# A transformer block on one core: banks and order of the attention steps

## Chip, cores and metric

One core of one Trainium2 chip runs the whole block in one launch. The metric is the device time of one execution in microseconds (us); the time given for a kernel is the median of its runs.

## What is computed

Eight sequences of 256 tokens and 288 features go through one transformer block whose norms and gates are driven by a condition vector; 16 heads of 18 features each, and an MLP of 1152. All inputs are fp32. Cut to what matters:

```python
mod = jax.nn.swish(c) @ w_mod + b_mod
sh_msa, sc_msa, g_msa, sh_mlp, sc_mlp, g_mlp = jnp.split(mod, 6, axis=1)
xn = _ln(x) * (1 + sc_msa[:, None, :]) + sh_msa[:, None, :]
qkv = (xn @ w_qkv + b_qkv).reshape(B, N, 3, NH, HD).transpose(2, 0, 3, 1, 4)
q, k, v = _ln(qkv[0], g_q), _ln(qkv[1], g_k), qkv[2]
attn = softmax(einsum('bhqd,bhkd->bhqk', q, k) * HD ** -0.5)
o = einsum('bhqk,bhkd->bhqd', attn, v)
x = x + g_msa[:, None, :] * (o @ w_proj + b_proj)      # heads joined again
xn2 = _ln(x) * (1 + sc_mlp[:, None, :]) + sh_mlp[:, None, :]
x = x + g_mlp[:, None, :] * (gelu(xn2 @ w1 + b1) @ w2 + b2)
```

## The kernel before

One sequence is one pass, numbered `p` = 0 to 7. Weights are split once into a high and a low part and stay on the chip. The order of each engine is written out by hand, and engines wait for each other by counting semaphores. Pass 0 also prepares weights (its order stands in the engines' preludes). `body` is pass 1 (with `older` false, since no MLP output of an earlier sequence is due yet), passes 2 to 5 (one loop, all alike) and pass 6; pass 7 has an order of its own. Within pass `p` the MLP of sequence `p - 1` and the first steps of sequence `p + 1` are woven in.

PSUM has eight banks of 512 fp32 columns. The steps of the attention of pass `p`, in PE's order:

- `scores(p, u)` (L604), called S0 to S7 here: the scores of two heads against all keys, 4 matmuls into a pair of banks. S0 goes to banks 2 and 3, S1 to 4 and 5, then 2/3 and 0/1 in turn. Exponentials of one pair are one ACT operation of 1024 columns, `exp(p, u)` (L1003), into `prob`, whose four slots are reused.
- `values(p, g)` (L623), V0 to V3: four heads, true fp32, 16 matmul records on column strips of 32; V0 and V2 write bank 4, V1 and V3 bank 5, 256 columns each. `attn_read(p, g)` (L1343) on DVE copies each to `attn`.
- `ln_transpose(0, p + 1, j)` (L561), T0, T1 and T2: the normalised x of the next sequence transposed into banks 6, 7 and 6 by `ln_place` (L219). T0 and T1 are 4 transposes, T2 is 2. On DVE `modulate(p + 1, j)` (L1208) reads each twice, and `split_x` (L1230) makes its low part. All of T2, its modulate and its split are needed before `qkv(p + 1, 0, ...)`.
- `down(p - 2, 4)`, the last step of an older MLP, 6 matmuls right behind S1 in passes 2 to 7 (called D). DVE then gates its output (`gate_y`, L1398), which frees banks 0 and 1; S3 waits for that (`s_yg`).
- `attn_transpose(p)` (L703), when all four groups are in `attn`.

Before the change PE's order in `attention` (L711) is T0 T1 S2 S3 V0 S4 T2 S5 V1 S6 S7 V2, then a third of qkv, V3 and the next third, and the attention's transposes. Each of S2 and S4 to S7 waits for the exponential that frees its pair of banks; V2 and V3 wait for the reads of V0 and V1. DVE's order puts the reads between modulate, split and one-time work: in pass 0 the low parts of w_proj and the first of w1 (`low_full`, `low_tail`, `low_w1`), in pass 1 three parts of w2 (`low_w2`, L1463), and in pass 1 also the norm of the first sequence's attention output (`normalise(1, 0, x2)`), whose transposes (`ln_transpose(1, 0, j)`) stand on PE between V2 and qkv.

A branch for large scores (`needs_shift`, L749) is not taken in the profile: S0 and S1 stand ahead of D, as in its `Else`.

Of the kernel before, what the change touches and what calls it, by code (L numbers as in the profile page):

```python
# [38 lines left out]
TILES = SEQ // P  # L39
# [25 lines left out]
def dit_block(nc, x, condT, w_mod, b_mod, w_qkv, b_qkv, g_q, g_k, w_proj, b_proj, w1, b1, w2, b2,  # L65
# [4 lines left out]
    with ExitStack() as ctx:  # L70
# [140 lines left out]
        def score_bank(u):  # L211

            return 4 if u == 1 else 2 if u % 2 == 0 else 0
# [5 lines left out]
        def ln_place(which, n, j):  # L219

            if is_int(n, 0):
                return ((6, 0), (7, 0), (6, SEQ))[j]
            return (((4, 2, 5) if is_last(n) else (4, 5, 3)) if which else (6, 7, 6))[j], 0
# [281 lines left out]
        def _(pe):  # L505
# [98 lines left out]
            def scores(p, u):  # L604

                if u % 4 == 0:
                    pe.wait_ge(s_kT, 4 * p + 3 + u // 4)
                if u == 0:
                    pe.wait_ge(s_qT, 3 * p + 3)
                if u == 4:  # L610
                    pe.wait_ge(s_qlast, p + 1)
                if u == 2 or u >= 4:
                    pe.wait_ge(s_exp, UNITS * p + u - 1)
                two = score_bank(u)
                for kt in range(TILES):
                    for j in range(2):
                        rows = slice(HALF * j, HALF * j + SROWS)
                        last = nc.tensor.matmul(psum[:, two + j, kt * SEQ:(kt + 1) * SEQ],  # L618
                                                kT[rows, u, kt * P:(kt + 1) * P], qT[rows, u, :],
                                                start=True, stop=True)  # L620
                last.then_inc(s_score, 1)

            def values(p, g):  # L623

                pe.wait_ge(s_exp, UNITS * p + 2 * g + 2)
                if g >= 2:
                    pe.wait_ge(s_attn, GROUPS * p + g - 1)
                for kt in range(TILES):
                    for c in range(4):
                        u, j = 2 * g + c // 2, c % 2  # L630
                        last = nc.tensor.matmul(  # L631
                            psum[32 * c:32 * c + 32, 4 + g % 2, 0:SEQ], v_ext[:, kt, 4 * g + c, :],
                            prob[:, u % 4, j * 2 * SEQ + kt * SEQ:j * 2 * SEQ + (kt + 1) * SEQ],
                            start=(kt == 0), stop=(kt == TILES - 1))
                last.then_inc(s_pv, 1)
# [75 lines left out]
            def attention(p, older):  # L711

                ln_transpose(0, p + 1, 0)
                ln_transpose(0, p + 1, 1)
                for g in range(GROUPS):
                    if g < GROUPS - 1:
                        scores(p, 2 * g + 2)
                        if g == 1:
                            pe.wait_ge(s_xv[0], 3 * p + 4)
                            ln_transpose(0, p + 1, 2)  # L720
                        if g == 0 and older:
                            pe.wait_ge(s_yg, (p - 1) * TILES)
                        scores(p, 2 * g + 3)
                    if g == GROUPS - 1:
                        pe.wait_ge(s_xv[0], 3 * p + 6)
                        pe.wait_ge(s_exp, UNITS * p + UNITS - 1)
                        if is_int(p, 1):
                            for j in range(3):
                                ln_transpose(1, 0, j)
                        qkv(p + 1, 0, (2,))  # L730
                    values(p, g)
# [201 lines left out]
        def _(act):  # L933
# [69 lines left out]
            def exp(p, u):  # L1003
# [4 lines left out]
                                     psum[:, score_bank(u):score_bank(u) + 2, :], ACT.Exp).then_inc(s_exp, 1)  # L1008
# [162 lines left out]
        def _(dve):  # L1171
# [36 lines left out]
            def modulate(n, j):  # L1208
# [3 lines left out]
                dve.wait_ge(s_zT[0], 3 * n + j + 1)  # L1212
# [130 lines left out]
            def attn_read(p, g):  # L1343
                dve.wait_ge(s_pv, GROUPS * p + g + 1)
                dve.wait_ge(s_oT, p * TILES)
                nc.vector.tensor_copy(attn[:, g, :], psum[:, 4 + g % 2, 0:SEQ]).then_inc(s_attn, 1)
# [190 lines left out]
            attn_read(0, 0)  # L1537
            split_x(0, 1, 0)
            split_x(0, 1, 1)
            modulate(1, 2)  # L1540
            split_x(0, 1, 2)
            attn_read(0, 1)
# [7 lines left out]
            attn_read(0, 2)  # L1550
            low_w1(0)
            attn_read(0, 3)
# [25 lines left out]
            def body(p, further, older):  # L1578
# [11 lines left out]
                attn_read(p, 0)  # L1590
                split_x(0, p + 1, 0)
                split_x(0, p + 1, 1)
                modulate(p + 1, 2)
                if not older:
                    low_w2(1)
                attn_read(p, 1)
                split_x(0, p + 1, 2)
                if older:
                    finish_y(p - 2)
                    round_x2(p - 1)  # L1600
                else:
                    dve.wait_ge(s_zT[0], 9)
                    normalise(1, 0, x2)
                attn_read(p, 2)
                if older:
                    hand_on(p - 1)
                    split_x2(p - 1)
                else:
                    low_w2(2)
                attn_read(p, 3)  # L1610
                if not older:
# [43 lines left out]
            attn_read(LAST, 0)  # L1655
            finish_y(m - 1)
            attn_read(LAST, 1)
            hand_on(m)
            attn_read(LAST, 2)
            attn_read(LAST, 3)  # L1660
# [52 lines left out]
```

## Time and profile before

| What | us |
|---|---|
| median of 3 runs (347.44 to 349.02) | 347.45 |
| the profiled execution's own time | 347.06 |
| its span in the trace | 345.3 |
| PE busy in the span | 323.4 |
| DVE busy | 266.2 |
| ACT busy | 208.5 |

A row of a timeline gives the start and length in us, the engine, the line of the kernel, the operation and the tiles; equal neighbours are merged (x4 is four of them, and they overlap in the pipeline). What stands in brackets is how long the engine was idle before it, and what released it. PE is the matmul stream and PEld its weight loads. The chain that ended last is followed back from the last instruction; in it overlapping matmuls are told as the time by which each lengthens the chain.

### The profile page before, as it was taken

The numbers are of one execution on the slowest core, as the hardware profiler recorded it, in microseconds if no ns is written. First come the engines' busy times: TensorE is split into PE (matmuls) and PEld (weight loads), VectorE is DVE, ScalarE is ACT, GpSimd is POOL, SyncE is SP. The second block draws the span as 40 slices with busy tenths as digits, with TensorE's granted clock in tenths as the row PEclk, the third lists the DMA queues.
The fourth block names the chain that finished last, engine by engine and source line by source line (L and its number), as shares of the span: only waits on it lengthen the run. The fifth ranks groups of instructions, "written<-read, shape, count | busy, mean of one in ns | idle before, by whom it ended". The sixth has DMA issues, their size and how long they took to land.

```text
span 345.3 us, 8254 instructions
## 1 busy us (share of the span) xinstructions
PE 323.4 (94%) x2806; PEld 279.6 (81%) x2806; DVE 266.2 (77%) x751; ACT 208.5 (60%) x351; POOL 64.0 (19%) x155
## 2 busy tenths in 40 slices
PE   8986798768999999999999999999999999999995
PEld 7666357745899689977999699969996899779995
DVE  3988288798988888978897988888888887647343
ACT  1746375646376838594757656683769376974432
POOL 7002000100063004500270007100630053001000
PEclk9998889869999999999999999999999999999999
DMA  7991101100100310031002100030101001000010
GB/s 243 275 313 41 38 11 43 27 27 2 17 2 2 106 36 3 0 100 39 0 0 79 58 0 0 10 105 22 51 0 20 34 8 48 19 35 2 2 51 34
DMA packets 13163, 16.43 MB, mean 48 GB/s; under 512 B 1556, under 2 KB 11850, under 8 KB 13136
## 3 DMA queue, kind: packets, MB, share of 16 engines
q1 hardware_dynamic: 12830, 15.41, 15.4%
q10 hardware_dynamic: 306, 0.67, 0.7%
q8 instruction: 16, 0.26, 0.3%
q14 instruction: 11, 0.09, 0.1%
HBM read 13.69 MB, written 2.38 MB: 47 GB/s over the span
## 4 chain that ended last, share of the span: by engine, by line
PE 75%; DVE 12%; issue 5%; ACT 3%; DMA 2%; POOL 1%; DVEq 0%; SPq 0%; ACTq 0%
PE psum L303 29%; PE psum L682 16%; PE psum L631 9%; PE psum L618 6%; PE psum L599 6%; PE psum L567 3%; PE psum L515 2%; PE psum L707 2%; DMA x_ln<-in_x 2%; PE psum L645 1%; PE psum L541 1%; DVE w_lo L1453 1%; DVE arena L1392 1%; ACT qk_stack L977 1%; DVE qk_sum L1253 1%
## 5 line engine op out<-in xcount | busy, mean ns | idle before, releaser
L1007 ACT ACTIVATE arena<-psum 128x1024 f32<-128x1024 f32 x64 | 61.8, 1024 | 13.3 <-PE psum L618 13.0
L1032 ACT ACTIVATE arena<-psum 128x512 f32<-128x512 f32 (+1 forms) x40 | 22.1, 553 | 46.9 <-PE psum L303 45.4
L682 PE MATMUL psum<-w_hi,hid_hi 128*128 128x288 f32 x144 | 44.4, 308 | 0.0
L469 POOL TENSOR_TENSOR arena<-arena,gain 128x288 f32<-128x288 f32 x16 | 12.2, 761 | 172.8 <-DVE arena L1308 172.8
L682 PE MATMUL psum<-w_hi,hid_lo 128*128 128x288 f32 x144 | 42.4, 295 | 0.0
L682 PE MATMUL psum<-w_lo,hid_hi 128*128 128x288 f32 x144 | 42.4, 295 | 0.0
L1388 DVE TENSOR_TENSOR hid_lo<-arena,hid_hi 128x512 fp32r<-128x512 f32 (+1 forms) x40 | 25.8, 644 | 20.2 <-ACT hid_hi L1032 20.1
L631 PE MATMUL psum<-arena,v_ext 128*32 128x256 f32 x512 | 36.0, 401 | 0.0
L618 PEld LDWEIGHTS psum<-qT,kT 55*128 55x128 f32 x256 | 19.4, 194 | 17.5 <-issue 12.3
L618 PE MATMUL psum<-qT,kT 55*128 55x256 f32 x256 | 29.5, 332 | 4.2 <-issue 2.2
L599 PE MATMUL psum<-ident_r,qk_stack 128*128 128x128 f32 x256 | 27.0, 254 | 4.6 <-DVE qk_stack L1319 4.1
L599 PEld LDWEIGHTS psum<-ident_r,qk_stack 128*128 128x128 f32 x256 | 25.5, 145 | 5.4 <-issue 3.4
L303 PE MATMUL psum<-xs_hi_mlp,w_hi 128*128 128x256 f32 x144 | 29.7, 287 | 0.0
L956 ACT ACTIVATE arena<-psum 128x576 f32<-128x576 f32 x16 | 10.3, 651 | 32.0 <-PE psum L303 28.6
L303 PE MATMUL psum<-xs_lo_mlp,w_hi 128*128 128x256 f32 x144 | 28.9, 282 | 0.0
L303 PE MATMUL psum<-xs_hi_mlp,w_lo 128*128 128x256 f32 x144 | 28.6, 280 | 0.0
L682 PEld LDWEIGHTS psum<-w_hi,hid_hi 128*128 128x128 f32 x144 | 27.1, 188 | 0.8
L682 PEld LDWEIGHTS psum<-w_lo,hid_hi 128*128 128x128 f32 x144 | 27.1, 188 | 0.0
L682 PEld LDWEIGHTS psum<-w_hi,hid_lo 128*128 128x128 f32 x144 | 27.1, 188 | 0.0
L303 PEld LDWEIGHTS psum<-xs_hi_mlp,w_hi 128*128 128x128 f32 x144 | 22.5, 189 | 0.7 <-issue 0.4
L631 PEld LDWEIGHTS psum<-arena,v_ext 128*32 128x32 f32 x512 | 13.7, 112 | 10.8 <-issue 1.8
L1032 ACT ACTIVATE hid_hi<-psum 128x512 fp32r<-128x512 f32 (+1 forms) x40 | 22.0, 550 | 0.0
(159 smaller groups left out, 796.8 us busy)
## 6 DMA issues: line engine op xcount, KB each, us to landing
x_ln<-in_x SPq DMA_DIRECT2D x8, 288.0 KB, 2.9
arena<-in_x SPq DMA_DIRECT2D x8, 288.0 KB, 2.9
out<-arena SPq DMA_DIRECT2D x7, 288.0 KB, 2.2
arena<-in_w SPq DMA_DIRECT2D x1, 1296.0 KB
arena<-in_w SPq DMA_DIRECT2D x1, 1152.0 KB
arena<-gate_scratch SPq DMA_DIRECT2D x8, 144.0 KB, 3.5
gate<-gate_scratch SPq DMA_DIRECT2D x8, 144.0 KB, 3.0
arena<-in_w_qkv SPq DMA_DIRECT2D x2, 432.0 KB, 6.4
```

Of the source, the lines that this page charges most:

```text
L303: last = nc.tensor.matmul(dst, lhsT, rhs, start=(n == 0), stop=(n == len(terms) - 1))
L469: nc.gpsimd.tensor_tensor(q_gained[:, t, :].rearrange("p (h d) -> p h d", d=HD), qk_norm[:, t, 0:H].rearrange("p (h d) -> p h d", d=HD), g ...
L515: last = nc.tensor.matmul(dst, silu[0:rows, k, :], raw[0:rows, k, i * H:(i + 1) * H], start=(k == 0), stop=(k == 2))
L567: last = nc.tensor.transpose(psum[0:rows, bank, at + t * P:at + (t + 1) * P], z[:, t, j * P:j * P + rows], ident[:, :])
L599: last = nc.tensor.transpose(psum[:, stack_bank(q, n) + c, k * P:(k + 1) * P].bitcast(F32R), qk_stack[:, t, c, 2 * u:2 * u + 2, :].rearran ...
L618: last = nc.tensor.matmul(psum[:, two + j, kt * SEQ:(kt + 1) * SEQ], kT[rows, u, kt * P:(kt + 1) * P], qT[rows, u, :], start=True, stop=True)
L631: last = nc.tensor.matmul(psum[32 * c:32 * c + 32, 4 + g % 2, 0:SEQ], v_ext[:, kt, 4 * g + c, :], prob[:, u % 4, j * 2 * SEQ + kt * SEQ:j ...
L682: last = nc.tensor.matmul(dst, a[:, slot, tok], w[:, f, :], start=False, stop=(f == FT - 1 and n == 2))
L956: nc.scalar.activation(squares[:, t, :].rearrange("p (c n) -> p c n", c=2), psum[:, 3 * t:3 * t + 2, 0:H], ACT.Square).then_inc(s_sq, 1)
L1007: nc.scalar.activation(prob[:, u % 4, :].rearrange("p (c n) -> p c n", c=2), psum[:, score_bank(u):score_bank(u) + 2, :], ACT.Exp).then_in ...
L1032: last = nc.scalar.activation(dst[:, slot, 0:n], psum[:, hidden_bank(m, i), 0:n], ACT.Gelu_apprx_tanh)
L1388: nc.vector.tensor_tensor(hid_lo[:, slot, 0:n], hidden[:, slot, 0:n], hid_hi[:, slot, 0:n], ALU.subtract).then_inc(s_hs, 1)
```

## The change

PE's order of passes 0 to 6 becomes S2 S3, T0 T1, V0, S4 S5, V1, T2, S6 S7, V2 and then as before. The scores use three pairs of banks: S0 to S7 go to 2/3, 4/5, 6/7, 2/3, 0/1, 6/7, 2/3 and 0/1. T0, T1 and T2 go to the two halves of bank 5, so they wait for the second exponential, which frees that bank. V0 to V3 go to the two halves of bank 4. DVE reads two of them in one operation of 512 columns, after V1 and after V3. In DVE's order the first such read stands behind the split of x's first two parts and ahead of modulate's third part; the second stands behind `hand_on` in passes 2 to 6, behind the low part of w1 in pass 0, and behind all of w2's low parts in pass 1. Pass 7 keeps its order and its places. The diff, cut to its core:

```diff
@@ score and values places @@
-        def score_bank(u):
-            return 4 if u == 1 else 2 if u % 2 == 0 else 0
+        def score_bank(p, u):
+            if is_last(p):
+                return 4 if u == 1 else 2 if u % 2 == 0 else 0
+            return (2, 4, 6, 2, 0, 6, 2, 0)[u]
+
+        def values_place(p, g):
+            return (4 + g % 2, 0) if is_last(p) else (4, g % 2 * SEQ)
@@ ln_place @@
-            return (((4, 2, 5) if is_last(n) else (4, 5, 3)) if which else (6, 7, 6))[j], 0
+            if which:
+                return ((4, 2, 5) if is_last(n) else (4, 5, 3))[j], 0
+            return 5, (0, SEQ, 0)[j]
@@ scores, on PE @@
-                if u == 2 or u >= 4:
-                    pe.wait_ge(s_exp, UNITS * p + u - 1)
-                two = score_bank(u)
+                if is_last(p):
+                    if u == 2 or u >= 4:
+                        pe.wait_ge(s_exp, UNITS * p + u - 1)
+                elif u == 3 or u >= 5:
+                    pe.wait_ge(s_exp, UNITS * p + u - 2)
+                two = score_bank(p, u)
@@ values, on PE @@
-                if g >= 2:
+                if is_last(p) and g >= 2:
                     pe.wait_ge(s_attn, GROUPS * p + g - 1)
+                elif g == 2:
+                    pe.wait_ge(s_attn, GROUPS * p + 2)
+                bank, at = values_place(p, g)
...
-                            psum[32 * c:32 * c + 32, 4 + g % 2, 0:SEQ], v_ext[:, kt, 4 * g + c, :],
+                            psum[32 * c:32 * c + 32, bank, at:at + SEQ], v_ext[:, kt, 4 * g + c, :],
@@ attention, on PE @@
+                scores(p, 2)
+                scores(p, 3)
+                pe.wait_ge(s_exp, UNITS * p + 2)
                 ln_transpose(0, p + 1, 0)
                 ln_transpose(0, p + 1, 1)
-                for g in range(GROUPS):
-                    if g < GROUPS - 1:
-                        scores(p, 2 * g + 2)
-                        if g == 1:
-                            pe.wait_ge(s_xv[0], 3 * p + 4)
-                            ln_transpose(0, p + 1, 2)
-                        if g == 0 and older:
-                            pe.wait_ge(s_yg, (p - 1) * TILES)
-                        scores(p, 2 * g + 3)
-                    if g == GROUPS - 1:
-                        pe.wait_ge(s_xv[0], 3 * p + 6)
-                        pe.wait_ge(s_exp, UNITS * p + UNITS - 1)
-                        if is_int(p, 1):
-                            for j in range(3):
-                                ln_transpose(1, 0, j)
-                        qkv(p + 1, 0, (2,))
-                    values(p, g)
+                values(p, 0)
+                if older:
+                    pe.wait_ge(s_yg, (p - 1) * TILES)
+                scores(p, 4)
+                scores(p, 5)
+                values(p, 1)
+                pe.wait_ge(s_xv[0], 3 * p + 5)
+                ln_transpose(0, p + 1, 2)
+                scores(p, 6)
+                scores(p, 7)
+                values(p, 2)
+                pe.wait_ge(s_xv[0], 3 * p + 6)
+                pe.wait_ge(s_exp, UNITS * p + UNITS - 1)
+                if is_int(p, 1):
+                    for j in range(3):
+                        ln_transpose(1, 0, j)
+                qkv(p + 1, 0, (2,))
+                values(p, 3)
                 qkv(p + 1, 0, (0,))
@@ modulate, on DVE @@
-                dve.wait_ge(s_zT[0], 3 * n + j + 1)
+                dve.wait_ge(s_zT[0], 3 * n + max(j + 1, 2))
@@ attn_read, on DVE @@
-            def attn_read(p, g):
-                dve.wait_ge(s_pv, GROUPS * p + g + 1)
+            def attn_read(p, h):
+                dve.wait_ge(s_pv, GROUPS * p + 2 * h + 2)
                 dve.wait_ge(s_oT, p * TILES)
-                nc.vector.tensor_copy(attn[:, g, :], psum[:, 4 + g % 2, 0:SEQ]).then_inc(s_attn, 1)
+                nc.vector.tensor_copy(attn[:, 2 * h:2 * h + 2, :],
+                                      psum[:, 4, :].rearrange("p (g n) -> p g n", g=2)).then_inc(s_attn, 2)
@@ DVE order, pass 0 @@
             modulate(1, 1)
-            attn_read(0, 0)
             split_x(0, 1, 0)
             split_x(0, 1, 1)
+            attn_read(0, 0)
             modulate(1, 2)
             split_x(0, 1, 2)
-            attn_read(0, 1)
...
             low_tail(W_PROJ).then_inc(s_wproj, 1)
-            attn_read(0, 2)
             low_w1(0)
-            attn_read(0, 3)
+            attn_read(0, 1)
@@ DVE order, passes 1 to 6 @@
-                attn_read(p, 0)
                 split_x(0, p + 1, 0)
                 split_x(0, p + 1, 1)
+                attn_read(p, 0)
                 modulate(p + 1, 2)
-                if not older:
-                    low_w2(1)
-                attn_read(p, 1)
                 split_x(0, p + 1, 2)
                 if older:
                     finish_y(p - 2)
                     round_x2(p - 1)
+                    hand_on(p - 1)
                 else:
+                    low_w2(1)
                     dve.wait_ge(s_zT[0], 9)
                     normalise(1, 0, x2)
-                attn_read(p, 2)
+                    low_w2(2)
+                attn_read(p, 1)
                 if older:
-                    hand_on(p - 1)
                     split_x2(p - 1)
                 else:
-                    low_w2(2)
-                attn_read(p, 3)
-                if not older:
                     hand_on(0)
                     round_x2(0)
                     split_x2(0)
```

## Rows read from the trace of the kernel before

**Rows 1.** The page's first part: busy us, share of the span, instructions

```profile
PE 323.4 (94%) x2806; PEld 279.6 (81%) x2806; DVE 266.2 (77%) x751; ACT 208.5 (60%) x351; POOL 64.0 (19%) x155
```

**Rows 2.** Busy by pass: length, PE, PEld, DVE, ACT, POOL; then granted clock, DMA, GB/s

```profile
186.85:223.38 36.53, 36.30 (x336) 32.25 (x335) 31.14 (x91) 24.10 (x41) 8.48 (x20) 1.00 0.10 32
...
39.80:71.46 31.66, 26.79 (x229) 21.02 (x230) 25.31 (x75) 20.86 (x34) 2.68 (x4) 0.89 0.15 40
...
71.46:113.67 42.21, 38.48 (x335) 33.16 (x335) 37.05 (x101) 25.30 (x42) 9.51 (x22) 0.92 0.03 5
```

**Rows 3.** Chain that ended last, in pass 3: start us, us, what

```profile
187.52 1.00 PE psum L682 x6
...
189.61 0.50 PE psum L618 x4
...
190.12 1.00 PE psum L631 x16
...
194.17 1.00 PE psum L631 x16
```

**Rows 4.** Timeline of pass 3: start us, us, instruction [idle before <-releaser]

```profile
187.52 3.84 ACT L1007 ACTIVATE arena<-psum 128x1024 f32<-128x1024 f32 x4 [0.17 <-PE psum L618]
...
189.61 0.50 PE L618 MATMUL psum<-qT,kT 55*128 55x256 f32 x4 [0.23 <-DVE arena L1392]
...
191.05 0.30 PEld L618 LDWEIGHTS psum<-qT,kT 55*128 55x128 f32 x4 [0.41 <-issue]
...
193.86 0.41 DVE L1241 TENSOR_TENSOR xs_tail_qkv<-xv_qkv,xs_tail_qkv 32x256 fp32r<-32x256 f32 x1
...
198.88 0.26 DVE L1352 RECIPROCAL o_recip<-psum 128x16 f32<-128x16 f32 x1 [0.94 <-PE psum L707]
```

**Rows 5.** Timeline of pass 1

```profile
74.16 1.11 PE L567 MATMUL psum<-ident,z 128*128 128x128 f32 x4 [1.97 <-DVE kT L1329]
...
75.68 0.54 DVE L1218 TENSOR_SCALAR xv_qkv<-psum,mod_cur_qkv 128x256 f32<-128x256 f32 x1 [0.23 <-issue]
...
77.49 1.05 DVE L1466 TENSOR_TENSOR w_lo<-arena,w_hi 128x864 fp32r<-128x864 f32 x1
...
78.79 0.75 DVE L1238 TENSOR_TENSOR xs_lo_qkv<-xv_qkv,xs_hi_qkv 128x256 fp32r<-128x256 f32 x2
...
83.75 0.85 PE L567 MATMUL psum<-ident,z 128*128 128x128 f32 x6 [1.13 <-DVE z L1203]
...
86.60 0.42 DVE L1346 COPY arena<-psum 128x256 f32<-128x256 f32 x1 [1.34 <-PE psum L631]
```

**Rows 6.** One line's times on DVE: the read of values, the read of transposed k

```profile
L1346 DVE COPY arena<-psum x32: 410/424/426, 44.4 to 307.5; 128x256 f32<-128x256 f32 x32
...
L1329 DVE CAST kT<-psum x30: 678/682/692, 31.4 to 296.4; 128x512 fp32r<-128x512 f32 x30
```

**Rows 7.** Timeline of pass 0

```profile
40.40 3.77 ACT L1007 ACTIVATE arena<-psum 128x1024 f32<-128x1024 f32 x4 [2.09 <-PE psum L618]
...
40.53 0.66 PE L567 MATMUL psum<-ident,z 128*128 128x128 f32 x4
...
41.08 0.54 DVE L1218 TENSOR_SCALAR xv_qkv<-psum,mod_cur_qkv 128x256 f32<-128x256 f32 x1 [5.88 <-PE psum L567]
...
42.42 1.93 PE L631 MATMUL psum<-arena,v_ext 128*32 128x256 f32 x16
...
42.44 0.53 DVE L1218 TENSOR_SCALAR xs_hi_qkv<-psum,mod_cur_qkv 128x256 fp32r<-128x256 f32 x1
...
45.59 0.54 DVE L1218 TENSOR_SCALAR xv_qkv<-psum,mod_cur_qkv 96x256 f32<-96x256 f32 x1
...
52.32 1.10 PE L707 MATMUL psum<-ident,arena 128*128 128x128 f32 x8 [0.43 <-DVE arena L1346]
```

**Rows 8.** Busy by stretch of pass 1, columns as in the second group

```profile
73.00:79.00 6.00, 4.84 (x33) 2.79 (x34) 5.67 (x14) 2.88 (x4) 0.82 (x2) 0.50 0.00 0
...
82.00:86.00 4.00, 2.87 (x37) 2.07 (x33) 3.23 (x8) 2.73 (x5) 0.00 (x0) 1.00 0.02 4
```

More of the change, by code:

```diff
@@ L1007, in exp @@
                 nc.scalar.activation(prob[:, u % 4, :].rearrange("p (c n) -> p c n", c=2),
-                                     psum[:, score_bank(u):score_bank(u) + 2, :], ACT.Exp).then_inc(s_exp, 1)
+                                     psum[:, score_bank(p, u):score_bank(p, u) + 2, :], ACT.Exp).then_inc(s_exp, 1)
             def o_read(p, t):
@@ L1341, in hand_on, with last_attn_read @@
                 nc.vector.tensor_copy(x2_prev, x2).then_inc(s_x2c, 1)
-            def attn_read(p, g):
-                dve.wait_ge(s_pv, GROUPS * p + g + 1)
+            def attn_read(p, h):
+                dve.wait_ge(s_pv, GROUPS * p + 2 * h + 2)
                 dve.wait_ge(s_oT, p * TILES)
-                nc.vector.tensor_copy(attn[:, g, :], psum[:, 4 + g % 2, 0:SEQ]).then_inc(s_attn, 1)
+                nc.vector.tensor_copy(attn[:, 2 * h:2 * h + 2, :],
+                                      psum[:, 4, :].rearrange("p (g n) -> p g n", g=2)).then_inc(s_attn, 2)
+            def last_attn_read(g):
+                dve.wait_ge(s_pv, GROUPS * LAST + g + 1)
+                dve.wait_ge(s_oT, LAST * TILES)
+                bank, at = values_place(LAST, g)
+                nc.vector.tensor_copy(attn[:, g, :], psum[:, bank, at:at + SEQ]).then_inc(s_attn, 1)
             def o_normalise(p, t):
@@ L1654, in _ @@
             split_x2(m)
-            attn_read(LAST, 0)
+            last_attn_read(0)
             finish_y(m - 1)
-            attn_read(LAST, 1)
+            last_attn_read(1)
             hand_on(m)
-            attn_read(LAST, 2)
-            attn_read(LAST, 3)
+            last_attn_read(2)
+            last_attn_read(3)
             for t in range(TILES):
```

## Prediction

> **What bounds it now.** I read the busy shares first: PE works 323.4 of 345.3 us [rows 1]. Then the busy times pass by pass [rows 2]. Pass 3 stands for passes 2 to 6: PE is busy 36.30 of 36.53 us there at a granted clock of 1.00, so a new order can win at most the idle 0.23 us a pass. Passes 0 and 1 are unlike that. In pass 0 PE is busy 26.79 of 31.66 us and DVE 25.31, in pass 1 38.48 and 37.05 of 42.21, with mean clocks of 0.89 and 0.92: PE and DVE wait for each other, and one-time weight work fills DVE. Third, the chain through pass 3 [rows 3]: it is PE all along, D at 187.52, S3 at 189.61, V0 at 190.12, V2 at 194.17. Last, the timeline [rows 4]: the 0.23 us is S3's wait for `gate_y`, and four exponentials run from 187.52 in 3.84 us, so the second ends at about 189.5 (an estimate: half of 3.84, and a little for the overlap).
>
> The changed order has fewer waits for scores, but it puts T0 and T1 behind the second exponential, and the first read of values behind V1 instead of V0. So I follow T0, T1, `modulate` and the reads.
>
> **Passes 2 to 6.** D ends at 188.52 [rows 3]. S2 has a free pair and S3 needs only the first exponential; at 0.50 each, S3's own time, they end at 189.5. The second exponential is done at about that time, so the new wait in front of T0 costs 0 to 0.1. T0 and T1 are four transposes; six take 0.85 [rows 5], so 0.57, and V0 starts at 190.1 against 190.12. The wait for `gate_y` is gone, since S4 comes a microsecond after it ends, but the exponential stands in its place: nothing is won. From V0 to V2 the same steps follow, so V2 starts at about 194.2 and ends at 195.2 as now.
>
> What is queued behind the read on DVE matters next. V1 ends at 190.1 plus V0, two scores and V1, 1.0 each: 193.1. A read of 256 columns takes 0.42; 512 columns I price by the copy of transposed k, 0.68 [rows 6]. The read ends at 193.85. Behind it stand the two operations of modulate's third part, 1.0 together (0.54 each, started 0.45 apart [rows 7]), and the 0.41 of the split: x is ready at 195.25, where it now is at 194.27 [rows 4]. PE asks for it at 195.2. A slack of 0.9 is spent and 0 to 0.1 charged. V2 waits for that read too, and has it 0.3 before it starts. The second read comes after V3 as before and is 0.26 longer, hidden by the third of qkv that PE does between V3 and the attention's transposes. `split_x2` moves behind that read; it first fills the 0.94 that DVE idles ahead of L1352 [rows 4], and PE then has three more thirds of qkv before it wants DVE's result. `hand_on` moves ahead, into time in which DVE would wait for V3. Nothing changes in DMA, SP's or POOL's order; POOL's copy of modulation columns waits for the later modulate, and is not wanted before the next pass. Bounds for a pass: -0.2 (the idle time all won) to +0.3 (0.1 at T0, 0.2 if x comes a little later than reckoned). I take 0, as rows on both sides meet within 0.1; five passes, -1.0 to +1.5.
>
> **Pass 0.** No D stands between S1 and the rest. T0 starts at 40.53 now, modulate at 41.08 [rows 7]. With the change PE does S2 at once, waits for the first exponential with S3, then for the second: four take 3.77 from 40.40, so it ends at 42.35. T0 and T1 come at a clock already down (the 16 records of V0 took 1.93 at 42.42, against 1.00 in pass 3 [rows 3, 7]), so I price them by those of pass 1 at that clock, 1.11 [rows 5]: 43.5. V0 costs 1.9: 45.3 with the clock coming back as now; S4, S5 and V1 1.9 more: 47.2. DVE has done modulate and split by 46.3 (43.5, four operations 1.9, the split 0.75 [rows 5]) and waits for V1. The read ends at 47.95, and modulate's third part, at 45.59 now, starts then: 2.35 late. From there to the attention's transposes, at 52.32, is 6.73 us, filled with DVE work that stays, but for three reads of 0.42 that become one of 0.68: 0.6 to 0.7 less. Transposes at 54.0, **+1.6**. They are followed by the last third of qkv, whose result DVE needs at once, so I let all of it pass. Bounds +0.8 (half absorbed by DVE's later waits) to +2.1 (nothing saved by the merged read, and T0 late by another 0.4).
>
> **Pass 1.** PE is late here anyway: T0 starts at 74.16 [rows 5] after a wait for k. Both exponentials are long done, so T0 and T1 are late only by S2 and S3, about 1.1 at the low clock. Modulate starts at 76.45 instead of 75.68: +0.8. Then `low_w2(0)` (1.05) and the split (0.75) make DVE ready at 80.0, but V1 ends at 80.4 only (T1 at 76.4, V0 1.9, S4 and S5 1.1, V1 1.0): +0.5 with the signalling. One read saved gives back 0.16. `normalise`, and with it the transposes at 83.75 for which PE already waited 1.13 [rows 5], come 1.15 late. V3 follows, and the read at 86.60 that DVE idles for: late by that, and 0.26 longer. **+1.3**, bounds +0.6 (half absorbed) to +1.8 (`low_w2(1)`, which now stands ahead of `normalise` without a read between, in full).
>
> **Switches of tile shape.** Between steps of different shapes PEld idles: 0.41 after V0 [rows 4]; yet on the chain V0 lengthens it by 1.00 only, and the next step follows, so I price a switch at 0. Counted from the code, switches stay 11 in passes 2 to 6 and fall from 12 to 10 in passes 0 and 1. If each did cost its 0.41, the sum would be 1.6 lower, 348.7. The Trainium skill (TensorEngine Tiling (Array Packing), Key Properties) says that a change of tiling mode drains TensorE, which would bear that case out; the chain here does not show the charge.
>
> **Sum.** 0 + 1.6 + 1.3 = +2.9. The profiled execution took 347.06 (span 345.3), 0.39 under the median of 347.45: 349.96 for such a one, 350.3 for the median. With all bounds at their ends it would be 347.8 to 352.9. A difference under 0.5%, 1.74 us, can hardly be told from none.
>
> **Rivals.**
> *The clock falls in pass 1.* PE would idle from about 82.6 to 84.9, 2.3 us instead of 1.13. After an idle time of 1.97 ahead of T0 [rows 5] the granted clock stood at 0.50 from 73 to 79 with PE busy 4.84 of 6 us; after the idle 1.13 it stayed at 1.00 [rows 8], the two levels being 1.2 and 2.4 GHz. The new gap is like the first. Work at half clock for as long as that loses half of 4.84, 2.4; a V step alone loses 0.9 (1.93 against 1.00 [rows 3, 7]). That gives 351.2 to 352.7; I say 352.2. Against it: two gaps are few to go by, and some of the loss may fall into PE's waits for DVE. The Trainium skill (TensorE: Matmul & The Clock Gate, Part 1) has the throttled clock as the default, released by activity; the rows agree.
> *The rounds of PE win.* In passes 2 to 6, at S3 and T2: if PE's steps in twos save the 0.23 and also the gaps between T and S, 0.6 a pass in all, 3.0 pays for passes 0 and 1: 347.4, not slower. It decides where V2 starts less than 6.1 us after D, now 6.65. For it: the gaps in PEld; against it: PE's idle time of 0.23 a pass in all.
> *The late vector work is absorbed.* Passes 0 and 1 end no later, as DVE's other waits shrink: 347.5, or 346.0 with 0.3 a pass from the shorter reads. It decides if the transposes of pass 0 start before 52.8. Against it: that DVE chain has hardly a gap.
> *The pairs don't come free.* If S2 finds banks 6 and 7 unread, the order stays as slow as its waits; k and q are read there before D ends, so I give it no chance of its own.
>
> **How the numbers follow.** Forecast 0.50; clock 0.15; PE's rounds 0.13; absorbed 0.12; switches charged in full 0.05; the rest 0.05. The first is slower by over 0.5% except for some 0.04 of it, the second always; the next three are mostly no change, with 0.10 faster. Faster 0.10, same 0.25, slower 0.65. The range leaves out the faster end of the absorbed case and the upper tail of the clock: 346.8 to 352.7; the forecast's own is 348.9 to 351.8.
>
> **What would show it.** Right: in pass 0 modulate starts near 43.5 and the transposes of attention near 54; in pass 1 the six transposes at L567 wait over 2 us; pass 3 stays at 36.5 with a wait for L1007 ahead of L567 in place of L1392's. Wrong: a pass 3 under 36.2, transposes of pass 0 before 52.8, or qkv waiting for L1241 by over 0.3 a pass.

## The result, and the profile after

The changed kernel takes 352.26 us (median; 351.84 to 354.01) against 348.24 (347.44 to 349.23) for the kernel before on the same chip: the ratio is 1.0124, with a 95% interval from 1.0074 to 1.0173, some 4.0 us slower where 2.9 were forecast. The number lies in the range. Its parts do not come out as the prediction split them, and that is what the experiments are about.

Runs of one kernel lie up to 4.6 us apart, the longer ones at a lower mean granted clock (in f2 below, 345.84 us at 0.989 and 350.45 at 0.971). So the measure below is the length of a pass in the profile, from one S0 to the next in the timeline of PE. Lines have moved: L567 is now L574, L1007 is L1024, L1218 is L1235, L1241 is L1258, L1346 is L1363, L1203 is L1220. In the kernels of the experiments some have moved again.

The page's first part of the changed kernel (busy us, share of the span, instructions), answering to [rows 1]:

```profile
PE 322.5 (92%) x2806; PEld 278.7 (79%) x2806; DVE 265.5 (76%) x737; ACT 208.8 (60%) x351; POOL 63.9 (18%) x155
```

Its busy times by pass (columns as in [rows 2]), for passes 0, 1 and 3:

```profile
40.73:72.80 32.07, 25.27 (x230) 19.59 (x230) 24.91 (x73) 20.86 (x34) 2.69 (x4) 0.95 0.14 39
72.80:117.41 44.61, 39.66 (x334) 33.93 (x335) 36.82 (x99) 25.22 (x42) 9.54 (x22) 0.89 0.02 5
191.55:228.34 36.79, 36.12 (x334) 32.09 (x334) 31.09 (x89) 24.18 (x41) 8.43 (x20) 1.00 0.11 32
```

PE is busy 0.9 us less and the span is 5.5 longer: no work was added, PE waits. Pass 1 alone is also busy 1.18 us longer, at a mean clock of 0.89 instead of 0.92 [rows 2]. In pass 3 it works 0.18 us less than before and idles 0.67 instead of 0.23 [rows 2]. The lengths by pass, in us:

```
pass          0      1      2      3      4      5      6    2 to 6
before    31.60  42.14  36.66  36.52  36.52  36.52  36.26   182.48
after     32.07  44.61  37.34  36.80  36.79  36.79  36.43   184.15
change    +0.47  +2.47  +0.68  +0.28  +0.27  +0.27  +0.17    +1.67
```

The other 0.87 us of the 5.5 lie ahead of S0 of pass 0, where no instruction was changed. Next the timeline of pass 3 of the changed kernel, on PE, then ACT and DVE, which answers to [rows 4]:

```profile
192.22 0.40 PE L695 MATMUL psum<-w_hi,hid_hi 128*128 128x288 f32 x1
...
193.21 0.74 PE L628 MATMUL psum<-qT,kT 55*128 55x256 f32 x8
194.34 0.65 PE L574 MATMUL psum<-ident,z 128*128 128x128 f32 x4 [0.39 <-ACT arena L1024]
194.92 1.07 PE L644 MATMUL psum<-arena,v_ext 128*32 128x256 f32 x16
...
198.63 1.07 PE L644 MATMUL psum<-arena,v_ext 128*32 128x256 f32 x16
199.98 0.53 PE L310 MATMUL psum<-w_hi,xs_hi_qkv 128*128 128x288 f32 x2 [0.28 <-DVE xs_tail_qkv L1258]
...
192.27 3.77 ACT L1024 ACTIVATE arena<-psum 128x1024 f32<-128x1024 f32 x4
...
197.89 0.69 DVE L1363 COPY arena<-psum 128x512 f32<-128x512 f32 x1 [0.19 <-PE psum L644]
...
199.51 0.41 DVE L1258 TENSOR_TENSOR xs_tail_qkv<-xv_qkv,xs_tail_qkv 32x256 fp32r<-32x256 f32 x1
```

The wait for `gate_y` [rows 4] is gone, and two waits stand in its place: 0.39 us ahead of T0 for the second exponential, 0.28 ahead of qkv for the split of x. Between V0 and V2 PE gained: 3.71 us instead of 4.05 [rows 3]. Of that 0.19 is S4 and S5, which take 0.67 in a row (195.92 to 196.59) and 0.43 each before; 0.15 is S6 and S7, 0.69 instead of 0.84, most likely as S7 no longer waits for the sixth exponential, which ended at 193.61 before. Counted from D, V0 starts 2.70 after it (2.60 before), V2 6.41 (6.65), and qkv 7.76 (7.65): the gain is spent by then. Another 0.15 goes late in the pass, where the transposes of the stack of k (L606 at 221.43) take 0.95 instead of 0.80. This looks like a third small wait: DVE's read of k, which frees a bank, ends 0.37 after these transposes begin (0.03 in the kernel before), and in pass 2 the same transposes wait 0.29 us for it by the trace.

Pass 0 of the changed kernel, PE and then DVE, answering to [rows 7]:

```profile
43.26 1.12 PE L574 MATMUL psum<-ident,z 128*128 128x128 f32 x4 [0.41 <-ACT arena L1024]
...
54.85 1.09 PE L720 MATMUL psum<-ident,arena 128*128 128x128 f32 x8 [1.20 <-DVE arena L1363]
...
60.10 0.54 PE L658 MATMUL psum<-ident_r,o_split 128*128 128x128 f32 x4 [0.43 <-DVE o_split L1394]
...
64.08 0.50 PE L310 MATMUL psum<-w_hi,o_stack 128*128 128x288 f32 x2 [1.33 <-ACT o_tail L1032]
...
44.48 0.54 DVE L1235 TENSOR_SCALAR xv_qkv<-psum,mod_cur_qkv 128x256 f32<-128x256 f32 x1 [8.84 <-PE psum L574]
...
48.77 0.53 DVE L1235 TENSOR_SCALAR xv_qkv<-psum,mod_cur_qkv 96x256 f32<-96x256 f32 x1
...
52.84 1.36 DVE L1477 TENSOR_TENSOR w_lo<-arena,w_hi 128x1152 fp32r<-128x1152 f32 x1
```

The transposes of attention start 14.12 us after S0, before 12.46 (52.32 [rows 7], with S0 at 39.86): 1.66 late. The projection behind them starts 23.35 after S0, before 21.68: still 1.67 late. Yet the pass is only 0.47 longer. What gave the rest back is in the timeline of the kernel before, at the same projection:

```profile
61.54 0.50 PE L303 MATMUL psum<-w_hi,o_stack 128*128 128x288 f32 x2 [1.34 <-ACT o_tail L1015]
...
63.25 0.68 PE L303 MATMUL psum<-w_lo,o_stack 128*128 128x288 f32 x2
```

There the pairs of matmuls begin at a full clock and end at half (0.68 against 0.43 for the same pair in the changed kernel). The execution profiled before lost its clock in the projection; the one after did not.

Pass 1 of the changed kernel, PE and then DVE, answering to [rows 5]:

```profile
76.65 1.12 PE L574 MATMUL psum<-ident,z 128*128 128x128 f32 x4
...
86.29 0.85 PE L574 MATMUL psum<-ident,z 128*128 128x128 f32 x6 [2.50 <-DVE z L1220]
...
88.41 1.93 PE L644 MATMUL psum<-arena,v_ext 128*32 128x256 f32 x16
...
77.87 0.54 DVE L1235 TENSOR_SCALAR xv_qkv<-psum,mod_cur_qkv 128x256 f32<-128x256 f32 x1 [1.08 <-PE psum L574]
...
83.95 1.06 DVE L1490 TENSOR_TENSOR w_lo<-arena,w_hi 128x864 fp32r<-128x864 f32 x1
...
90.47 0.69 DVE L1363 COPY arena<-psum 128x512 f32<-128x512 f32 x1 [3.01 <-issue]
```

And the stretch of V3 in it, by windows (columns as in [rows 8]):

```profile
88.00:90.00 2.00, 2.00 (x19) 0.73 (x17) 0.00 (x0) 0.64 (x2) 0.00 (x0) 0.50 0.36 68
```

PE waits 2.50 us for `normalise`, and V3 behind it runs at half clock, 1.93 us instead of 1.07. The last read of values starts 17.67 after S0; before it was 15.14 [rows 2, 5].

### The profile page after: what moved, and what is told of

The parts are those of the page before. It is cut to its first block, busy times and chain, and to the rows that moved or that the text cites. A ratio compares the mean times of both kernels' runs of the same rounds, so it can differ in the third digit from the quotient of the medians.

```text
span 350.8 us, 8222 instructions
## 1 busy us (share of the span) xinstructions
PE 322.5 (92%) x2806; PEld 278.7 (79%) x2806; DVE 265.5 (76%) x737; ACT 208.8 (60%) x351; POOL 63.9 (18%) x155
## 4 chain that ended last, share of the span: by engine, by line
PE 46%; issue 13%; DVE 7%; ACT 5%; POOL 3%; ACTq 0%; DVEq 0%; POOLq 0%
PE psum L310 23%; PE psum L695 11%; PE psum L644 5%; PE psum L606 2%; PE psum L628 2%; ACT L1018 1%; PE psum L574 1%; ACT arena L1024 1%; PE psum L658 1%; PE psum L720 1%; ACT arena L966 1%; POOL qk_square L466 1%; DVE xv_qkv L1235 1%; POOL qk_rstd L468 1%; POOL qk_square L462 1%
## 5 line engine op out<-in xcount | busy, mean ns | idle before, releaser
L1024 ACT ACTIVATE arena<-psum 128x1024 f32<-128x1024 f32 x64 | 61.4, 1025 | 13.8 <-PE psum L628 13.0
L644 PE MATMUL psum<-arena,v_ext 128*32 128x256 f32 x512 | 36.9, 408 | 0.0
L606 PE MATMUL psum<-ident_r,qk_stack 128*128 128x128 f32 x256 | 26.8, 250 | 4.9 <-DVE qk_stack L1336 4.1
L628 PE MATMUL psum<-qT,kT 55*128 55x256 f32 x256 | 25.4, 316 | 5.6 <-DVE kT L1346 2.3
L606 PEld LDWEIGHTS psum<-ident_r,qk_stack 128*128 128x128 f32 x256 | 25.1, 143 | 5.8 <-issue 3.5
L628 PEld LDWEIGHTS psum<-qT,kT 55*128 55x128 f32 x256 | 18.3, 195 | 14.2 <-issue 9.1
L994 ACT ACTIVATE qk_stack<-arena 128x576 fp32r<-128x576 f32 x32 | 20.9, 686 | 2.5 <-DVE arena L1325 1.5
```

Of the source, the lines that this page charges most:

```text
L606: last = nc.tensor.transpose(psum[:, stack_bank(q, n) + c, k * P:(k + 1) * P].bitcast(F32R), qk_stack[:, t, c, 2 * u:2 * u + 2, :].rearran ...
L644: last = nc.tensor.matmul(psum[32 * c:32 * c + 32, bank, at:at + SEQ], v_ext[:, kt, 4 * g + c, :], prob[:, u % 4, j * 2 * SEQ + kt * SEQ:j ...
L994: nc.scalar.activation(qk_stack[:, t, c, :, 0:SHIFT].rearrange("p h (r d) -> p h r d", r=3)[:, :, places, :], src.rearrange("p (h o d) -> ...
L1024: nc.scalar.activation(prob[:, u % 4, :].rearrange("p (c n) -> p c n", c=2), psum[:, score_bank(p, u):score_bank(p, u) + 2, :], ACT.Exp).t ...
```

## The experiments

My theory after the comparison: the loss has three parts, DVE's late order in passes 0 and 1, the clock that pass 1 loses behind its longer wait, and two small waits in each of passes 2 to 6. The rival is the prediction's split: passes 2 to 6 are free, and all of it is late vector work in passes 0 and 1.

### e1 and e2: the two halves of the change

e1 keeps order and places of before in passes 0 and 1, e2 in passes 2 to 6. The edit is a predicate that picks the one or the other order in `attention`, in the places and waits, and in DVE's body; here with e1's return (in e2 it is `isinstance(p, int) and p <= 1`), and without the old order itself:

```diff
+        def twos(p):
+            return not (isinstance(p, int) and p <= 1) and not is_last(p)
...
-            if is_last(p):
+            if not twos(p):
                 return 4 if u == 1 else 2 if u % 2 == 0 else 0
             return (2, 4, 6, 2, 0, 6, 2, 0)[u]
```

> Passes 0 and 1 in the order and with the places of before, passes 2 to 6 in the new ones. Theory A (the steady passes pay too: T0 waits 0.39 us for the second exponential and qkv 0.28 us for the late split of x, the scores in twos give 0.34 back): passes 3, 4 and 5 last 36.8 us as in the changed kernel against 36.52 before, pass 2 is 0.3 to 0.7 longer, pass 0 and pass 1 stand at 31.6 and 42.1; the whole is 1.0 to 1.8 us above before. Theory B (the prediction: passes 2 to 6 are free, all of the loss is in passes 0 and 1): passes 3 to 5 at 36.5, the whole within 0.4 us of before.

> The complement: passes 0 and 1 in the new order, passes 2 to 6 as before. Theory A: passes 0 and 1 keep what they lost in the changed kernel (together 2.5 to 3.5 us, of which most in pass 1), passes 3 to 5 return to 36.5, the whole is 2 to 3 us above before and 1.0 to 1.8 below the changed kernel. Theory B: the whole stays within 0.4 us of the changed kernel, 4 above before.

e1 took 349.1 us, 1.0059 of before (1.0037 to 1.0080), and e2 352.24, 1.0133 (1.0102 to 1.0163); before was 347.19 beside them. By windows, e1's passes 0 and 3, then e2's passes 0, 1 and 3:

```profile
40.93:71.51 30.58, 25.36 (x228) 19.50 (x228) 25.32 (x75) 20.97 (x34) 2.69 (x4) 0.94 0.15 40
188.78:225.57 36.79, 36.12 (x335) 32.10 (x334) 31.07 (x89) 24.18 (x41) 8.43 (x20) 1.00 0.11 32
```

```profile
43.30:75.43 32.13, 25.31 (x229) 19.64 (x230) 24.93 (x73) 20.84 (x34) 2.69 (x4) 0.95 0.15 38
75.43:120.00 44.57, 39.68 (x333) 33.93 (x333) 36.81 (x99) 25.19 (x42) 9.51 (x22) 0.89 0.02 5
193.20:229.72 36.52, 36.29 (x334) 32.23 (x333) 31.14 (x91) 24.08 (x41) 8.46 (x20) 1.00 0.11 32
```

The steady passes pay, and with them alone the kernel is slower: passes 2 to 6 last 184.14 in e1 and 182.50 in e2. That falsifies "passes 2 to 6 are free". Four numbers missed. e1 as a whole is 1.9 us over before by the medians, just above the 1.0 to 1.8. Its pass 0, in the old order, lasts 30.58, not 31.6: it is the pass of before with the clock kept in the projection. Its pass 1 lasts 43.15, not 42.1, as V1 and V2 ran at half clock there (1.93 and 1.50 us). And e2 as a whole came out 5 us over before, not 2 to 3: its passes behave as forecast, but its profiled execution reaches S0 of pass 0 only at 43.30, and its six runs spread from 350.09 to 353.53. No edit touches that stretch. The granted clock was 0.66 there from 10 to 20 us and again from 30 to 40, where the profile of before had 1.00 and 0.83; why it fell stays open.

### e3: normalise first in pass 1

```diff
-                    low_w2(1)
                     dve.wait_ge(s_zT[0], 9)
                     normalise(1, 0, x2)
+                    low_w2(1)
                     low_w2(2)
```

> One edit: in pass 1 normalise(1,0) goes ahead of low_w2(1), which takes 1.06 us. Theory A (the late DVE order makes PE idle 2.5 us at the six transposes, and the half clock behind that gap costs as much again): the wait falls to 1.4 us, V3 behind it takes 1.0 to 1.1 us instead of 1.93, pass 1 lasts 42.8 to 43.6 instead of 44.6, the whole is 1.0 to 2 us under the changed kernel. Rival (low_w2(1) is only shifted behind, the last read of attention comes as late, and DVE's sum of work sets the end of pass 1): pass 1 stays within 0.3 of 44.6, the whole within 0.4 of the changed kernel.

The timeline of pass 1 of e3, on PE:

```profile
84.94 0.84 PE L574 MATMUL psum<-ident,z 128*128 128x128 f32 x6 [1.53 <-DVE z L1220]
...
86.65 1.07 PE L644 MATMUL psum<-arena,v_ext 128*32 128x256 f32 x16
```

Pass 1 lasts 42.36, 2.25 less than in the changed kernel and 0.2 more than before. The edit moves `normalise` by 0.97 us (the wait falls from 2.50 to 1.53), and it gains more than twice that, since the clock stays up behind the shorter wait. The whole took 351.14 us, 1.0126 of before (1.0103 to 1.0149). It does not show the 1.0 to 2 us expected: the changed kernel stands at 1.0124 of before, and at 1.0143 when run again (a2 below), all within each other's intervals. The gain is shown in pass 1 of one profile; the runs hold other stretches where the clock differs.

### a2 and e6: the clock in pass 1 by itself

a2 is the changed kernel again. e6 gives PE something to do in the wait, eight fp32 matmuls of 128x128 (`keep_clock`), which are 16 records in the trace:

```diff
                 if is_int(p, 1):
+                    keep_clock(8, 3)
                     for j in range(3):
                         ln_transpose(1, 0, j)
```

> The changed kernel once more, as the measure for the three beside it. Passes 2 to 6 as in its first profile to 0.1 us (37.34, 36.8, 36.8, 36.8, 36.43). If pass 0 gained and lost by the clock alone in the profiles so far, it lasts either about 32.1 us (clock kept in the projection) or about 33.5 (halved there), and nothing between; pass 1 about 44.6. If the spread has another cause, pass 0 lies anywhere.

> The changed kernel with eight small matmuls on data at hand (nothing reads their product) behind V2 of pass 1, in the 2.5 us in which PE waits for the six transposes. Theory A (the half clock behind that wait costs by itself): the six transposes start as late as before, V3 takes 1.0 to 1.1 us instead of 1.93, pass 1 lasts 43.3 to 43.9 instead of 44.6. Rival (behind the wait DVE's chain sets the end, and a faster V3 only waits for it): pass 1 stays at 44.3 to 44.7.

a2 took 352.1 us, 1.0143 of before (1.0107 to 1.0179); its passes last 32.19, 44.53, 37.32, 36.80, 36.80, 36.78 and 36.39. e6 took 351.26, 1.0118 (1.0079 to 1.0158). PE's timeline of pass 1 in e6:

```profile
83.66 2.02 PE L517 MATMUL psum<-ident 128*128 128x128 f32 x16
86.10 0.88 PE L574 MATMUL psum<-ident,z 128*128 128x128 f32 x6 [0.42 <-DVE z L1221]
...
87.84 1.07 PE L644 MATMUL psum<-arena,v_ext 128*32 128x256 f32 x16
```

The six transposes start 13.43 us after S0, as late as in a2 (13.52), but V3 takes 1.07 instead of 1.94, and pass 1 lasts 43.25: 1.28 less for the clock alone. So of the 2.4 that pass 1 lost, the clock is 1.3 and DVE's order 1.1. The whole is 0.84 us under a2 on the same chip, which the intervals do not tell from none.

### e5 and e9: the two waits of the steady passes

e5 exchanges the pairs of S0 and S1, so that T0 and T1 need the first exponential alone, and puts them between S2 and S3. e9 adds that qkv's third waits for the tail of x only at the matmul that reads it.

```diff
-            return (2, 4, 6, 2, 0, 6, 2, 0)[u]
+            return (4, 2, 6, 2, 0, 6, 2, 0)[u]
...
                 scores(p, 2)
-                scores(p, 3)
-                pe.wait_ge(s_exp, UNITS * p + 2)
+                pe.wait_ge(s_exp, UNITS * p + 1)
                 ln_transpose(0, p + 1, 0)
                 ln_transpose(0, p + 1, 1)
+                scores(p, 3)
                 values(p, 0)
```

```diff
             for n, (a, w) in enumerate(terms):
+                if n == len(terms) - 1 and tail_wait is not None:
+                    pe.wait_ge(*tail_wait)
...
-                pe.wait_ge(s_xs[0], 3 * q + 3)
+                pe.wait_ge(s_xs[0], 3 * q + (2 if parts[0] == 2 and t == 0 else 3))
```

> The pairs of banks of S0 and S1 are exchanged, so that T0 and T1 need the first exponential alone; they stand behind S2, and S3 behind them. Theory A (the wait for the second exponential is what the steady passes pay): no wait ahead of T0 in passes 2 to 6, V0 starts 0.3 to 0.45 us sooner after D, passes 3 to 5 last 36.4 to 36.5 instead of 36.8; in pass 0 T0 starts about 0.9 us sooner and the transposes of attention with it; the whole is 2 to 3 us under the changed kernel. Rival (PE's own steps are the bound, and the two more changes of tile shape that this order brings eat the wait): passes 3 to 5 stay at 36.7 to 36.8, the whole within 1 us of the changed kernel.

> As e5 (pairs of S0 and S1 exchanged, T0 and T1 behind the first exponential), and PE waits for the tail of x only ahead of the one matmul of qkv's third that reads it. Theory A (in e5 the late split of x is what is left of the loss): the wait of 0.28 ahead of qkv goes, passes 3 to 5 last 36.25 to 36.35 instead of 36.57, under before's 36.52. Rival (another wait is as late: the seventh exponential, or the second read of values ahead of the transposes): passes 3 to 5 stay above 36.45.

PE's timeline of e5, in pass 0 and then in pass 3:

```profile
63.42 0.82 PE L310 MATMUL psum<-w_hi,o_stack 128*128 128x288 f32 x2 [1.34 <-ACT o_tail L1032]
...
193.51 0.50 PE L628 MATMUL psum<-qT,kT 55*128 55x256 f32 x4
193.94 0.66 PE L574 MATMUL psum<-ident,z 128*128 128x128 f32 x4
194.58 0.51 PE L628 MATMUL psum<-qT,kT 55*128 55x256 f32 x4
```

Passes 3 to 5 of e5 last 36.57, where 36.4 to 36.5 were expected: no wait ahead of T0, V0 sooner, 0.22 of the 0.28 gained. In pass 0 T0 came 0.9 us sooner, but V1 only 0.08, and the transposes of attention did not follow (14.05 us after S0): DVE's first read stands behind V1. Splitting S2 from S3 costs some of it: two scores apart take 0.43 each, in a row 0.67 together, 0.19 less. The whole did not follow (352.41 us, 1.0159, 1.0135 to 1.0183): pass 0 is 33.48, as its projection began at half clock (0.82 for a pair that takes 0.50). e9 took 350.41 us (1.0094, 1.0062 to 1.0125), and its PE timeline has no wait ahead of qkv in pass 3; its window follows:

```profile
196.58 1.07 PE L647 MATMUL psum<-arena,v_ext 128*32 128x256 f32 x16
197.66 0.53 PE L312 MATMUL psum<-w_hi,xs_hi_qkv 128*128 128x288 f32 x2
...
189.71:226.00 36.29, 36.28 (x335) 32.16 (x334) 31.09 (x89) 24.19 (x41) 8.43 (x20) 1.00 0.10 33
```

Passes 3 to 5 last 36.30, 36.29 and 36.29, under before's 36.52. So without the two waits the steady loss of 0.27 is a gain of 0.23 a pass. That gain is the idle time of before, all of it won: PE is busy 36.28 us, as before (36.30 [rows 2]). What S4 and S5 in a row had saved (busy 36.12 in the changed kernel) the split of S2 and S3 takes back (0.19 by the same two lengths). Pass 2 falls to 36.80 only, 0.14 over before; two waits are left in it, 0.16 ahead of S3 for an exponential and 0.26 late in the pass for DVE's read of k. No run takes these away.

### e8: the best of both

e8 takes passes 0 and 1 from before and passes 2 to 6 from e9.

> Passes 0 and 1 in the old order, passes 2 to 6 as in e9. Theory A (the loss of passes 0 and 1 comes from the order of DVE and the clock there, and the steps in twos are worth a little where the waits are taken away): passes 0 and 1 together 72.5 to 74 us as before, passes 2 to 6 together 181.3 to 181.8 against 182.48, the whole 0.5 to 1.3 us under before. Rival (the two do not add): the whole within 0.3 of before or above it.

It took 346.3 us beside 347.43 for before: 0.9968, from 0.9947 to 0.9989. It is some 0.3% faster than before, and passes 0 and 1 together last 72.55, within the forecast. Its pass 3, by windows:

```profile
186.35:222.63 36.28, 36.27 (x334) 32.16 (x333) 31.08 (x89) 24.18 (x41) 8.44 (x20) 1.00 0.11 33
```

PE idles 0.01 us in it, and passes 2 to 6 sum to 181.75 against 182.48.

### b2 and e7: pass 0

b2 is the kernel before, profiled again. e7 takes the changed kernel and moves `low_w1(0)`, which delayed the second read:

```diff
-            low_w1(0)
             attn_read(0, 1)
...
             for t in range(TILES):
                 o_normalise(0, t)
+            low_w1(0)
             qk_variance(1, 0)
```

> The kernel before, profiled once more. If the 1.0 us by which its pass 0 was longer (31.60) than the same order in e1 and e8 (30.58, 30.57) is the clock of that one execution, pass 0 lasts about 30.6 where the clock stays up in the projection, or 31.6 and more where it falls again; passes 1 to 6 as before to 0.15. If it is something of the code, pass 0 lasts 31.6 with the clock up.

> The changed kernel with low_w1(0), 1.36 us of DVE, taken from between the two reads of values in pass 0 and put behind the second normalisation of attention. Theory A (the late read makes the transposes of attention late, and all of that passes to the end of pass 0): the transposes start 12.7 to 13.0 us after S0 instead of 14.1, pass 0 lasts 30.9 to 31.7 at a full clock instead of 32.1. Rival (DVE has no idle time behind, its sum of work sets the end of pass 0): the transposes come as early, pass 0 stays at 32.0 to 32.3.

b2's pass 0 lasts 32.60, longer than the one of the changed kernel, with the clock up in the projection. Neither of the two expected causes is it; PE's timeline shows a third place:

```profile
46.81 1.93 PE L631 MATMUL psum<-arena,v_ext 128*32 128x256 f32 x16
...
49.82 1.93 PE L631 MATMUL psum<-arena,v_ext 128*32 128x256 f32 x16
```

V1 and V2 ran at half clock too, where the first profile of before took 1.07 for each; why the clock fell there in the one execution and not in the other stays open. So the old order's pass 0 has lasted 30.57, 30.58, 31.60 and 32.60 us, by where the clock fell; the new one 32.04 to 32.19 in five profiles (the changed kernel, a2, e2, e3, e6), all with the clock down at T0 and V0 alone. Against e1 and e8, where V1, V2 and the projection ran at full clock as they do in these five, the new order costs 1.5; over the executions seen it costs 0.8 (31.34 against 32.11 in the mean).

e7's timeline on PE:

```profile
53.03 1.09 PE L720 MATMUL psum<-ident,arena 128*128 128x128 f32 x8
...
59.15 0.54 PE L658 MATMUL psum<-ident_r,o_split 128*128 128x128 f32 x4 [1.31 <-DVE o_split L1394]
...
63.12 0.82 PE L310 MATMUL psum<-w_hi,o_stack 128*128 128x288 f32 x2 [1.34 <-ACT o_tail L1032]
```

The transposes come 12.92 us after S0, 1.2 sooner, as theory A had it; but the next step then waits 1.31 instead of 0.43, and the projection starts 23.01 after S0 instead of 23.35. Of the 1.2 only 0.34 are left at the projection: here the rival, DVE's sum of work, is nearer. Then the clock fell in the projection, pass 0 lasted 33.26, and the whole 353.71 (1.0169, 1.0149 to 1.0189).

### f1 and f2: filling the waits

```diff
             o_back(0, 1)
-            keep_clock(2, 2)
+            keep_clock(5, 2)
...
                 first_scores(p, older)
+                if is_int(p, 1):
+                    keep_clock(6, 7)
```

> As e8, with small matmuls on data at hand in two places where PE waits: three more ahead of the projection of pass 0, six behind the first two scores of pass 1. Theory A (the clock that falls in those waits costs by itself): V0 of pass 1 takes 1.07 us instead of 1.93, pass 1 lasts 40.3 to 41.4 instead of 41.98, pass 0 30.6 in every execution; the whole is 1 to 2.5 us under e8, 2 to 3.5 under before. Rival (DVE's chain sets the end of pass 1): V0 is faster, pass 1 stays at 41.7 to 42.1, the whole within 0.6 of e8.

> The kernel before with the same small matmuls in the same two places. Theory A: pass 1 falls as in f1, passes 2 to 6 stay at 36.66, 36.52, 36.52, 36.52 and 36.26, so that f1 stands 1.0 to 1.1 us under it. Rival: as in f1, no gain, within 0.6 of before.

Both theories missed pass 1. f1 took 347.65 us (0.9999, 0.9979 to 1.0018), f2 348.55 (1.0015, 0.9985 to 1.0044): neither is under its unfilled kernel. Passes 2 to 6 came as forecast, and f1 stands 0.9 us under f2 by the medians. f1's pass 0 lasts 32.58, with V1 and V2 at half clock as in b2, and f2's 30.48. PE's timeline of pass 1 in f1, then the same wait and V3 in e8:

```profile
75.28 1.07 PE L654 MATMUL psum<-arena,v_ext 128*32 128x256 f32 x16
...
83.46 0.84 PE L582 MATMUL psum<-ident,z 128*128 128x128 f32 x6 [2.96 <-DVE z L1257]
...
85.78 1.94 PE L654 MATMUL psum<-arena,v_ext 128*32 128x256 f32 x16
...
83.38 0.85 PE L582 MATMUL psum<-ident,z 128*128 128x128 f32 x6 [1.67 <-DVE z L1255]
...
85.09 1.07 PE L654 MATMUL psum<-arena,v_ext 128*32 128x256 f32 x16
```

V0 does take 1.07 instead of 1.59 (e8; 1.93 in the first profile of before), so PE is done sooner; but DVE's `normalise` comes when it came, 12.14 us after S0 (12.13 in e8), the wait grows from 1.67 to 2.96, and the clock falls behind it. Pass 1 lasts 43.43 instead of 41.98, and 43.53 in f2, with the same wait of 2.96. Speed won in front of a wait for DVE was worse than useless here: the wait grew by it, and the clock fell behind it.

## Why the prediction was right or wrong

**The sum** was +2.9 (pass 0 +1.6, pass 1 +1.3, passes 2 to 6 none). The first pair of profiles gives +0.5, +2.5 and +1.7; the means of all profiles in either order (pass 1: 42.14, 42.00, 43.15, 41.98 in the old, 44.61, 44.53, 44.57 in the new) give +0.8, +2.3 and +1.6. That is 4.6 to 4.7 in all, beside 4.0 and 4.7 by the medians of the two sets of runs. Passes 0 and 1 together came out at the 2.9 that I gave them, and that is luck: the clock hid 1.0 of the loss in pass 0 (31.60 in that profile of before, 30.58 in e1) and added 1.3 in pass 1. The rest is the steady passes, priced at nothing. The sign and the range held, but the split did not: by the first pair each of the three parts lies outside the bounds that I gave it (+0.8 to +2.1, +0.6 to +1.8, -1.0 to +1.5).

**Pass 0: the mechanism and its size were right up to the projection.** Less the 0.87 us by which this execution started later, modulate starts at 43.61 (forecast 43.5), its third part, behind the read of V0 and V1, at 47.90 (47.95), and the transposes at 53.98 (54.0), 1.66 late (the forecast's own dates give 1.7, where it wrote 1.6). "I let all of it pass" held to the projection (1.67 late). The step that failed was the comparison with one execution: before's own pass 0 held the projection at half clock, which the changed one did not.

**Pass 1: the vector part was right, the clock was a rival with too small a chance.** The six transposes are 1.20 later after S0 than before, forecast 1.15, and e6 leaves 1.1 of the loss when it takes the clock away. The rival of the falling clock came true in that place, with a price of 1.3 (a2 against e6) where I had said 1.9. I gave it 0.15 on the ground that two gaps are few to go by. The runs have more: in this place waits of 1.13, 1.53, 1.60 and 1.67 us (before, e3, b2, e8) and e6's filled one kept V3 at about 1.07, while waits of 2.49 or 2.50 (the changed kernel, a2, e2, e5, e9, e7) and 2.96 (f1, f2) all gave a V3 of 1.51 to 1.94.

**Passes 2 to 6: two terms of about 0 were mis-sized.** DVE's date was right: x ready 7.73 after D by the forecast (195.25), 7.70 by the trace. T0's and V0's dates were within 0.15 too (V0 at 190.1 by the forecast, 2.58 after D; it was 2.70). What failed is PE's own side: I let V2 follow "the same steps" in the same 4.05 us, and they took 3.71. V2 therefore started 0.27 sooner than forecast (6.41 after D instead of 6.68), and PE found x late. "A slack of 0.9 is spent and 0 to 0.1 charged" was 0.28 of waiting. At T0 "0 to 0.1" was 0.39, since S2 and S3 took 0.74 together and not 1.0. All in all passes 3 to 5 lost 0.27 or 0.28 each, just inside the bound of +0.3 that I gave and did not use; with the 0.68 of pass 2 the five lost 1.67, outside it.

**The rival "the rounds of PE win"** had its mechanism right in part: scores in twos do save time, and PE is busy 0.18 us less in pass 3 of the changed kernel. It forecast 0.6 a pass; the best seen is 0.23 in e9 (36.29 against 36.52), which is the idle time alone. In the changed kernel V2 starts 6.41 after D, between the 6.65 of before and the 6.1 from which it would have decided. It lost to the two waits.

**Switches priced at 0** was a little low. A score step that stands alone takes 0.43 on PE's chain, two in a row 0.67: splitting a pair costs 0.19, less than half of the 0.41 that PEld idles. It does not go by the number of switches: counted as for passes 0 and 1, that is 12 in passes 2 to 6 (not 11), before and after alike, and V1 takes 1.00 on the chain ahead of T2 as ahead of a score. The Trainium skill (TensorEngine Tiling (Array Packing), Key Properties) has a change of tiling mode drain TensorE. No run here shows whether a drain is what makes up the 0.19.

**What would show it:** of the four signs, modulate, the transposes and the wait of over 2 us came as written, and the wait for the exponential stands where it was expected; pass 3 at 36.5 did not, and qkv's wait, 0.28, stayed just below the 0.3 that I had named as the sign of being wrong.

## What to carry to other kernels

Where an engine is busy for all but 0.2 us of a stage, price a new order from both sides of every new wait: a step that gets faster arrives sooner at the next wait, and a gain of 0.34 turns into a wait of 0.28 unless what it waits for moves too. Waiting for a datum at the one instruction that reads it, and asking for the earliest producer that will do (e9), made a loss of 0.27 a pass into a gain of 0.23, which is all that PE idled there before. And compare passes, not whole runs, when single executions differ in where the clock falls.

## What the runs showed of the hardware that was not expected

- The same code, pass 0 of before, lasted from 30.57 to 32.60 us in four profiles, as V1 and V2, the projection, or neither ran at half the granted clock. A single profile of a stage with idle stretches is good to about 2 us here.
- In pass 1 the half clock followed the longer wait of PE, whether DVE came later (the changed kernel) or PE sooner (f1): V3 took 1.07 us behind a wait of 1.67 (e8), 1.94 behind 2.50 (a2). Eight matmuls whose product nobody reads, put in that wait, gave 1.28 us back (e6). Six put ahead of another stretch took 1.45 away (f1 against e8), as PE then reached the next wait sooner. The Trainium skill (TensorE: Matmul & The Clock Gate, Part 1) has the throttled clock as the default, released by activity; e6 agrees, where V3 took 1.07 us behind the filled wait.
